# A gates stage laid out anew on VectorE and TensorE, with 20 and 48 products that nobody reads

## The chip, the cores and the metric

The kernel runs on one core of a Trainium2 chip. The metric is the device time of one execution in microseconds; a time of several runs is their median. A core has TensorE (products of matrices, results in PSUM), VectorE, ScalarE, GpSimd and SyncE, each with a queue of instructions of its own that it works off in order. Engines meet through semaphores: an instruction may wait until a semaphore has reached a value, and may raise one when it is done. Transfers between the device's memory (HBM) and the core's memory (SBUF) are issued by SyncE here, and scatters by row numbers by GpSimd. In the profile the engines are called PE, DVE, ACT, POOL and SP.

## What is computed

128 graphs of 128 nodes with 128 features go through a graph layer with a gated update, and then through a layer of eight experts of which each node uses two. Cut to what matters here:

```python
x = x + gnn(layernorm(x), adj)          # x: (128, 128, 128)
#   in gnn, behind convolution and messages:
    r = sigmoid(gi_r + gh_r)
    z = sigmoid(gi_z + gh_z)
    nn_ = tanh(gi_n + r * gh_n)
    gru = (1.0 - z) * nn_ + z * x
x = x + ffn(layernorm(x))
#   in ffn:
    probs = softmax(flat @ router_w.T)                 # 8 numbers a node
    topk_probs, topk_idx = top_k(probs, 2)
    topk_probs = topk_probs / (sum(topk_probs) + 1e-09)
    h = silu(flat @ w1[e].T) * (flat @ w3[e].T)
    out = sum over the two experts of topk_probs * (h @ w2[e].T)
```

## The kernel before, in words

The kernel has four stages. The first makes the states of every group of four graphs (512 nodes) and saves them in HBM. The second multiplies the convolution's spectra, in units that are split into a high and a low half in 16 bits (a value is carried as two such halves almost everywhere, and a product is then three: high by high, high by low, low by high). The third, the **gates stage**, is the one that is changed. The fourth runs 142 expert tiles of 256 rows.

The gates stage is a loop over 32 groups, `gates_body`, that is written out once for each engine; `gates_loop` runs eight rounds of four groups, of which five (20 groups) are a rolled loop and the others stand as straight code ahead of and behind it. An iteration `g` works at several groups at once, so that each engine always has some step to do. `st.has(-4)` guards work on group g-4. In an iteration there are:

- group g: the inverse transform of the spectra (16 products in bank 0, `conv2_ps`), 18 products of the saved states in banks 1 to 4, and the sum `ysum` on VectorE; ScalarE makes `y` and its high half `yh`, VectorE the low half `yl`, and TensorE the nine last products (`gates_ps`).
- group g-1: the gates `rt`, `zt`, `nn` (ScalarE), `rhn`, `npre`, `zd`, `gru` (VectorE), the difference `dxn` (GpSimd), and the transposes of `gru` (TensorE, bank 6).
- group g-2: `x2`, the sum with the input (VectorE), into one of four buffers `rows`; then its statistics for the second normalization (VectorE), and their power -0.5 (GpSimd).
- group g-3: the bias `nbias` of the normalization (VectorE), `xn2` (ScalarE), its transposes (TensorE, bank 5), and the low half (GpSimd).
- the router's products, `logits`, on TensorE: before, for group g-3 at the end of the iteration.
- group g-4: the routing on VectorE: the two largest of eight (`max`, `max_index`), their probabilities, the picks as zeros and ones, and from a rank product on TensorE the row that each node is sent to (`rank_of`, `slotf`, `slot`). The exponential is ScalarE's.
- group g-5: four scatters of 128 rows each by GpSimd, two ahead of `dxn` and two behind it. A buffer of `rows` is written again by `x2` four groups later, which waits for the scatters of the group that had it (semaphore `scattered`).

What sets the order is the code: each engine does its part of `gates_body` from top to bottom. `after` is a wait that rides on the next instruction, `after_apart` one that VectorE's sequencer does by itself. GpSimd's row in an iteration is scatter, scatter, `dxn`, scatter, scatter, low half, power. SyncE loads the spectra and states of later groups and issues two transposing loads of expert weights a group.

Ahead of the gates stage SyncE stores the last spectral units and loads the first back, and TensorE waits for that (`y_landed`). Behind it the totals of the rows give each expert's region, SyncE fills the ends of the regions and issues the first tiles' loads, and TensorE waits for `expert_landed`, `packed_ready` and the first tile.

Of the kernel before, what the change touches and what calls it, by code (L numbers as in the profile page):

```python
# [13 lines left out]
P = 128  # L14
GB = 4
# [66 lines left out]
def build(nc, x, adj, w_se, b_se, conv1_w, bn1_g, bn1_b, bn1_m, bn1_v, conv2_w, bn2_g, bn2_b, bn2_m, bn2_v,  # L82
# [25 lines left out]
    with ExitStack() as ctx:  # L108
# [55 lines left out]
        PICK_STEPS = 7  # L164
        SLOT_STEPS = 4
# [111 lines left out]
        lshift, lexp = [small() for _ in range(2)]  # L277
        topi = carve(GB * NE).bitcast(mybir.dt.uint32).rearrange("p (b e) -> p b e", b=GB)
        prob = small(GB * TOPK)
# [106 lines left out]
        slot_step = sem("slot_step")  # L386
# [504 lines left out]
        def _(act):  # L891
# [64 lines left out]
            def gates_body(st):  # L956
# [69 lines left out]
        def _(dve):  # L1026
# [147 lines left out]
            def gates_body(st):  # L1174
                g = st.g
                if st.has(-3):
                    p = st.side(-3)
                    after_apart(dve, ln2_power, g(-3) + 1)
                    dve.scalar_tensor_tensor(out=nbias[p], in0=mvb[p][:, :, 0], scalar=-1.0, in1=rstdb[p], op0=ALU.mult, op1=ALU.mult).then_inc(ln2_rstd, 1)
# [23 lines left out]

                n = [0]

                def step(ins):
                    n[0] += 1
                    ins.then_inc(pick_step, 1)
                    after_apart(dve, pick_step, g(-4) * PICK_STEPS + n[0])

                if st.has(-4):
                    p = st.side(-4)
# [4 lines left out]
                    step(ins)  # L1217
# [3 lines left out]
                    step(ins)  # L1221
# [4 lines left out]
                if st.has(0):  # L1226
                    after(dve, yh_ready, g(0) + 1)
                    after(dve, gates_ps, g(-1) + 1)
                    dve.tensor_tensor(yl, y, yh, ALU.subtract).then_inc(yl_ready, 1)
                if st.has(-1):  # L1230
                    after(dve, dxn_ready, g(-1) + 1)
                    after(dve, zt_ready, g(-1) + 1)
                    dve.scalar_tensor_tensor(out=zd, in0=zt, scalar=1.0, in1=dxn, op0=ALU.add, op1=ALU.mult).then_inc(zd_ready, 1)  # L1233
                    after(dve, zd_ready, g(-1) + 1)
                    after(dve, gruT_ps, g(-2) + 1)
                    dve.scalar_tensor_tensor(out=gru, in0=zd, scalar=0.5, in1=nn, op0=ALU.mult, op1=ALU.add).then_inc(gru_ready, 1)
                if st.has(-4):
                    dve.wait_ge(lexp_ready, g(-4) + 1)
                    step(dve.tensor_reduce(lsum, lexp, AX.X, ALU.add))
                    step(dve.reciprocal(lrec, lsum))  # L1240
# [127 lines left out]
        def _(pe):  # L1368
# [152 lines left out]
            def gates_body(st):  # L1521
# [39 lines left out]
                if st.has(0):  # L1561
                    after(pe, yl_ready, g(0) + 1)
                    for gate, o in ((0, 1), (1, 2), (2, 3)):
                        ins = product(bank[o][:, :], gate * 3, yh, yl, False, True)
# [116 lines left out]
```

## Time and profile before

| | us |
|---|---|
| median of 3 runs | 1306.95 |
| lowest and highest | 1306.33, 1311.88 |
| the profiled execution's own time | 1306.68 |
| its span in the profile | 1304.6 |
| TensorE busy (85% of the span) | 1108.7 |
| VectorE busy (75%) | 972.2 |
| ScalarE busy (56%) | 736.2 |
| GpSimd busy (52%) | 671.9 |

The span goes from the first to the last instruction of the profile; the time of an execution is about two microseconds longer. The rows below are of four kinds. A row of stretches gives each engine's busy time (and its instructions) in a piece of the span, the mean granted clock of TensorE as a share of 2.4 GHz (0.50 is the lower level, 1.2 GHz), the share of the transfer engines and the rate in GB/s. A row in order of time has the start, the duration, the engine, the line of the program, the operation, what it writes and reads, and in brackets the idle time ahead of it with what ended it. A row of a line gives minimum, median and maximum. Lines are those of the kernel before, in the changed kernel they stand some numbers further on.

### The profile page before, as it was taken

Reading aid. Unit: us, or ns where it says so; the run is one execution under the profiler, and the core shown is the slowest. Engines: PE = TensorE matmul, PEld = TensorE weight load, DVE = VectorE, ACT = ScalarE, POOL = GpSimd, SP = SyncE. Lnnn points to the kernel's source line nnn. Section 1 sums busy time; section 2 is a strip of 40 time slices with the busy share of each in tenths; the row PEclk is TensorE's granted clock in tenths of the full one; section 3 lists DMA queues with packets and bytes.
Section 4 is the critical chain, followed back from the end, with each engine's and each line's share of the span. In section 5 each row is a group of like instructions: output and inputs, shape, how many; then the busy total and the mean of one; then the engine's idle time right before and its main releaser. Section 6 shows DMA issues by size and latency. Waiting matters only on the chain.

```text
span 1304.6 us, 36771 instructions
## 1 busy us (share of the span) xinstructions
PE 1108.7 (85%) x9490; PEld 815.4 (62%) x9491; DVE 972.2 (75%) x3436; ACT 736.2 (56%) x1688; POOL 671.9 (52%) x761
## 2 busy tenths in 40 slices
PE   4999999889798888888878842999999849999994
PEld 2777777648554444444444431788888748888884
DVE  4688888585368877777777872788888838888884
ACT  2788887783255544545455440566666526666663
POOL 4245454106225656556565662466666626666664
PEclk9999999999899888889988865999999979999997
DMA  6966666445656555545555115997887745555451
GB/s 167 259 199 217 194 222 192 160 95 160 215 143 162 156 163 149 166 138 158 148 154 151 60 50 154 212 218 202 218 216 200 176 79 121 125 131 125 116 139 50
DMA packets 288539, 207.54 MB, mean 159 GB/s; under 512 B 149959, under 2 KB 265138, under 8 KB 288466
## 3 DMA queue, kind: packets, MB, share of 16 engines
q1 hardware_dynamic: 270962, 161.52, 47.4%
q0 software_dynamic: 17504, 45.13, 11.0%
q8 instruction: 36, 0.59, 0.2%
q14 instruction: 37, 0.30, 0.1%
HBM read 94.56 MB, written 88.67 MB: 140 GB/s over the span
## 4 chain that ended last, share of the span: by engine, by line
PE 47%; DVE 22%; issue 14%; POOL 7%; SPq 4%; ACT 2%; DMA 2%; DVEq 1%; POOLq 0%; ACTq 0%
PE bank L1617 7%; PE bank L1619 6%; PE bank L1618 6%; PE bank L1632 3%; PE bank L1631 3%; PE bank L1633 3%; POOL spare L866 3%; PE bank L1448 2%; POOL out_dram L882 2%; DVE spare L1043 2%; DVE work L1233 2%; DVE work L1192 2%; PE bank L1416 2%; DVE spare L1241 2%; PE bank L1435 2%
## 5 line engine op out<-in xcount | busy, mean ns | idle before, releaser
L1002 ACT ACTIVATE slots<-bank 128x256 f32<-128x256 f32 x426 | 162.9, 382 | 213.1 <-PE bank L1619 203.8
L1617 PE MATMUL bank<-slots,spectral 128*128 128x256 f16 x852 | 236.1, 277 | 45.9 <-DMA slots<-routed 21.7
L1322 DVE SCALAR_TENSOR_TENSOR slots<-bank,slots 128x256 f32<-128x256 f32 x426 | 179.4, 421 | 110.9 <-ACT slots L1002 109.2
L1618 PE MATMUL bank<-slots,spectral 128*128 128x256 f16 x852 | 235.0, 276 | 0.0
L1619 PE MATMUL bank<-slots,work 128*128 128x256 f16 x852 | 234.9, 276 | 0.0
L882 POOL DMA_INDIRECT joined<-work,slots x142 | 140.4, 989 | 114.0 <-issue 63.9
L882 POOL DMA_INDIRECT out_dram<-work,slots x142 | 141.4, 996 | 106.6 <-issue 58.7
L1328 DVE TENSOR_TENSOR slots<-slots 128x256 f16<-128x256 f32 x426 | 177.5, 417 | 2.3 <-issue 2.3
L1007 ACT ACTIVATE slots<-slots 128x256 f16<-128x256 f32 x426 | 174.1, 409 | 2.8 <-DVE slots L1322 2.8
L1631 PE MATMUL bank<-spectral,slots 128*128 x852 | 152.2, 219 | 4.3 <-DVE work L1343 4.2
L1633 PE MATMUL bank<-spectral,slots 128*128 x852 | 150.9, 219 | 2.0 <-issue 2.0
L1632 PE MATMUL bank<-work,slots 128*128 x852 | 151.1, 220 | 1.0 <-issue 1.0
L848 POOL DMA_INDIRECT routed<-work,spare x128 | 130.6, 1020 | 32.8 <-issue 32.5
L1617 PEld LDWEIGHTS bank<-slots,spectral 128*128 x852 | 83.6, 98 | 71.7 <-issue 54.9
L966 ACT ACTIVATE work<-work,coef 128x512 f32<-128x512 f32 x32 | 23.1, 722 | 148.6 <-DVE work L1195 148.6
L1619 PEld LDWEIGHTS bank<-slots,work 128*128 x852 | 84.3, 99 | 11.5 <-issue 0.3
L1631 PEld LDWEIGHTS bank<-spectral,slots 128*128 128x128 f16 x852 | 83.3, 98 | 9.7 <-issue 8.2
L1618 PEld LDWEIGHTS bank<-slots,spectral 128*128 x852 | 84.4, 99 | 7.2
L1343 DVE SCALAR_TENSOR_TENSOR work<-bank,work 128x128 f32<-128x128 f32 x284 | 86.0, 346 | 0.8 <-PE bank L1633 0.8
L1633 PEld LDWEIGHTS bank<-spectral,slots 128*128 128x128 f16 x852 | 83.4, 98 | 3.3 <-issue 3.3
L1515 PE MATMUL bank<-slots,gwh 128*128 128x512 f16 x192 | 85.0, 443 | 0.0
L1632 PEld LDWEIGHTS bank<-work,slots 128*128 128x128 f16 x852 | 83.2, 98 | 2.7
(258 smaller groups left out, 2898.3 us busy)
## 6 DMA issues: line engine op xcount, KB each, us to landing
saved_states<-slots SPq DMA_DIRECT2D x32, 768.0 KB, 4.7
slots<-saved_states SPq DMA_DIRECT2D x32, 768.0 KB, 4.6
work<-routed SPq DMA_DIRECT2D x71, 260.0 KB
xring<-in_x_dram SPq DMA_DIRECT2D x64, 256.0 KB, 3.1
work<-joined SPq DMA_DIRECT2D x71, 130.0 KB
conv_spectrum<-xring SPq DMA_DIRECT2D x33, 256.0 KB, 2.3
work<-in_adj_dram SPq DMA_DIRECT2D x32, 256.0 KB, 3.6
work<-conv_spectrum SPq DMA_DIRECT2D x32, 256.0 KB
```

What stands on the lines that cost most here:

```text
L848: pool.indirect_dma_start(routed, bass.IndirectOffsetOnAxis(ap=slot[p][:, b:b + 1], axis=0), rows[p][:, b, 0:ROW], None).then_inc(scattere ...
L882: pool.indirect_dma_start(to, bass.IndirectOffsetOnAxis(ap=dest[d][:, b:b + 1], axis=0), tile[l][:, b, X2:X2 + width], None).then_inc(lane ...
L1002: act.activation(act1[c], h1_of(st, 0, c), ACT.Silu, scale=1.0 / WS).then_inc(act1_ready, 1)
L1007: act.activation(hidh[st.side(off)][c], hid[c], ACT.Copy).then_inc(hidh_ready, 1)
L1322: dve.scalar_tensor_tensor(out=hid[c], in0=h3_of(st, off, c), scalar=1.0 / WS, in1=act1[c], op0=ALU.mult, op1=ALU.mult).then_inc(hid_ready, 1)
L1328: dve.tensor_tensor(hidl[s][c], hid[c], hidh[s][c], ALU.subtract).then_inc(hidl_ready, 1)
L1617: pe.matmul(o, hi[:, at], xh, start=True, stop=False)
L1618: pe.matmul(o, hi[:, at], xl, start=False, stop=False)
L1619: ins = pe.matmul(o, lo[:, at], xh, start=False, stop=True)
L1631: pe.matmul(o, hidh[s][c][:, cols], w2h[:, at], start=c == 0 and b == 0, stop=False)
L1632: pe.matmul(o, hidh[s][c][:, cols], w2l[:, at], start=False, stop=False)
L1633: ins = pe.matmul(o, hidl[s][c][:, cols], w2h[:, at], start=False, stop=c == EC - 1 and b == GT - 1)
```

## The change

On VectorE the group is laid out anew. The bias `nbias` goes from its head to behind `ysum`. The shift of all eight logits by the largest is gone: VectorE negates the largest (`negmax`), and ScalarE's exponential takes it as its bias, in four instructions. The first reciprocal and the two probabilities are gone too, since they cancel: with the sum s of the exponentials, the weight of a pick is its exponential over (e1 + e2 + 1e-9 s), and this is what `den`, `lrec` and `dinv` now hold. The steps of the routing are spread between `yl`, `zd` and `gru`, so that what a step needs is some instructions back, and one semaphore `pick_step` counts ten of them.

On TensorE the router's products go from the end of an iteration (group g-3) to behind the inverse transform of the next (the same group, now g-4). The nine products of `yl` go ahead of the rank and of the transposes of `xn2`. A helper `keep_busy` issues products of `ones` with 512 columns of weights into bank 2, which nobody reads: 20 behind the wait for the last spectral unit, 48 behind the transposes of the tile table.

```diff
+                    after(act, slots_ready, g(-5) + 1)
+                    for b in range(GB):
+                        ins = act.activation(lexp[:, b, :], top[:, b, :], ACT.Exp, bias=negmax[:, b:b + 1])
+                    ins.then_inc(lexp_ready, 1)
-                    act.activation(lexp, lshift, ACT.Exp).then_inc(lexp_ready, 1)
...
-                    dve.tensor_tensor(lshift, top, top[:, :, 0:1].to_broadcast([P, GB, NE]), ALU.subtract).then_inc(lshift_ready, 1)
+                    dve.tensor_scalar(negmax, top[:, :, 0], -1.0, None, ALU.mult).then_inc(lshift_ready, 1)
...
-                    step(dve.tensor_reduce(lsum, lexp, AX.X, ALU.add))
-                    step(dve.reciprocal(lrec, lsum))
-                    step(dve.tensor_tensor(prob, lexp[:, :, 0:TOPK], lrec.unsqueeze(2).to_broadcast([P, GB, TOPK]), ALU.mult))
-                    step(dve.scalar_tensor_tensor(out=den, in0=prob[:, :, 0], scalar=1e-9, in1=prob[:, :, 1], op0=ALU.add, op1=ALU.add))
-                    step(dve.reciprocal(dinv, den))
+                    summed = mark(dve.tensor_reduce(lsum, lexp, AX.X, ALU.add))
...
+                    second_added = mark(dve.scalar_tensor_tensor(out=den, in0=lsum, scalar=1e-9, in1=lexp[:, :, 1], op0=ALU.mult, op1=ALU.add))
...
+                    both_added = mark(dve.scalar_tensor_tensor(out=lrec, in0=den, scalar=1.0, in1=lexp[:, :, 0], op0=ALU.mult, op1=ALU.add))
+                    after_apart(dve, picks_ready, g(-4) + 1)
+                    counted = mark(dve.tensor_reduce(pickedsum, picks[p].rearrange("p b k e -> p k e b"), AX.X, ALU.add))
+                    after_apart(dve, pick_step, both_added)
+                    inverted = mark(dve.reciprocal(dinv, lrec))
+                    after(dve, rank_ps, g(-4) + 1)
+                    placed = mark(dve.tensor_tensor(rank_of, picks[p], rank, ALU.mult))
...
+            def keep_busy(products):
+
+                for _ in range(products):
+                    pe.matmul(bank[2][:, :], ones[:, :], gwh[:, 0:GB, :], start=True, stop=True)
...
             pe.wait_ge(unit_low, NW)
+            keep_busy(20)
...
+            pe.wait_ge(zt_ready, NG)
+            keep_busy(48)
             pe.wait_ge(expert_landed, (NG - 8) * 2 * 16)
```

How the instructions stand, before and now. VectorE in a group of the rolled loop, from the statistics of one iteration to the indices of the next; before, L1179 is `nbias`, L1187 `x2`, L1192 `rhn`, L1195 `npre`, L1201 `ysum`, L1216 the maxima, L1218 the shift:

```order
L1043 BN_STATS spare<-work 128x6 x4
L1047 BN_AGGR spare<-spare 128x2 x4
L1179 SCALAR_TENSOR_TENSOR spare<-spare 128x4
L1187 TENSOR_TENSOR work<-bank,xring 128x4x128
L1192 SCALAR_TENSOR_TENSOR work<-work 128x512
L1195 SCALAR_TENSOR_TENSOR work<-bank,work 128x512
L408 REGISTER_ALU
L1201 SCALAR_TENSOR_TENSOR work<-bank,coef,slots 128x512
L1216 MAX spare<-bank 128x8 x4
L408 ISA
L1218 TENSOR_TENSOR spare<-spare 128x32
L1220 MAX_INDEX spare<-spare,bank 128x8 x4
```

The same place now, where L1210 is `nbias`, L1205 `ysum`, L1215 the maxima and L1218 the negation:

```order
L1048 BN_AGGR spare<-spare 128x2 x4
L1191 TENSOR_TENSOR work<-bank,xring 128x4x128
L1196 SCALAR_TENSOR_TENSOR work<-work 128x512
L1199 SCALAR_TENSOR_TENSOR work<-bank,work 128x512
L406 REGISTER_ALU
L1205 SCALAR_TENSOR_TENSOR work<-bank,coef,slots 128x512
L1210 SCALAR_TENSOR_TENSOR spare<-spare 128x4
L1215 MAX spare<-bank 128x8 x4
L406 ISA
L1218 TENSOR_SCALAR spare<-spare 128x4
L1220 MAX_INDEX spare<-spare,bank 128x8 x4
L1225 TENSOR_TENSOR work<-work 128x512
```

`nbias` moved behind four instructions of 512 columns, and `yl` (L1225) came up directly behind the indices. Next VectorE from `gru` on, before (L1236 `gru`, L1239 to L1245 the probabilities, L1258 `rank_of`; the rows on L408 are the waits done apart):

```order
L1236 SCALAR_TENSOR_TENSOR work<-work 128x512
L1239 TENSOR_REDUCE spare<-spare 128x4
L408 REGISTER_ALU
L1240 RECIPROCAL spare<-spare 128x4
L408 REGISTER_ALU
L1241 TENSOR_TENSOR spare<-spare 128x8
L408 REGISTER_ALU
L1242 SCALAR_TENSOR_TENSOR spare<-spare 128x4
L408 REGISTER_ALU
L1243 RECIPROCAL spare<-spare 128x4
```

And now, where L1238 is `zd`, L1245 `gru`, L1251 the count of the picks and L1255 `rank_of`:

```order
L1234 TENSOR_REDUCE spare<-spare 128x4
L1238 SCALAR_TENSOR_TENSOR work<-work 128x512
L406 REGISTER_ALU
L1241 SCALAR_TENSOR_TENSOR spare<-spare 128x4
L1245 SCALAR_TENSOR_TENSOR work<-work 128x512
L406 REGISTER_ALU
L1249 SCALAR_TENSOR_TENSOR spare<-spare 128x4
L1251 TENSOR_REDUCE spare<-spare 128x16
L406 REGISTER_ALU
L1253 RECIPROCAL spare<-spare 128x4
L1255 TENSOR_TENSOR spare<-spare,bank 128x64
```

Other work moved in between the links of the chain. TensorE at the turn of an iteration, before: the last of the nine products of `yl` (L1516, L1517 on `work`), the transposes of `gru` (L1570), the router (L1576) and the next inverse transform (L1530):

```order
L1516 MATMUL bank<-work,gwh 128x512
L1517 MATMUL bank<-work,gwl 128x512
L1570 MATMUL bank<-ident,work 128x128 x4
L1576 MATMUL bank<-routerT,spare 128x8 x4
L1530 MATMUL bank<-table,work 128x128
```

And now, with the rank (L1568 to L1571), the transposes of `xn2` (L1577) and of `gru` (L1583), and the inverse transform (L1536):

```order
L1521 MATMUL bank<-work,gwh 128x512
L1522 MATMUL bank<-work,gwl 128x512
L1568 MATMUL bank<-spare,tri 128x64
L1569 MATMUL bank<-carry,ones 128x64
L1571 MATMUL bank<-spare,ones 128x48
L1571 MATMUL bank<-spare,ones 128x32
L1571 MATMUL bank<-spare,ones 128x16
L1577 MATMUL bank<-ident,work 128x128 x4
L1583 MATMUL bank<-ident,work 128x128 x4
L1536 MATMUL bank<-table,work 128x128
```

The rank and the transposes of `xn2` moved behind the nine products, and the router left the turn; it stands behind the inverse transform.

## Rows read from the trace of the kernel before

**Rows 1.** Stretches: length, busy PE, PEld, DVE, ACT, POOL; clock, transfer share, GB/s.

```profile
397.50:435.20 37.70, 31.36 (x195) 17.21 (x192) 32.23 (x135) 19.80 (x39) 23.22 (x24) 0.95 0.60 165
435.20:704.70 269.50, 225.19 (x1285) 119.33 (x1283) 206.59 (x900) 132.48 (x260) 155.88 (x160) 0.89 0.54 153
704.70:756.70 52.00, 46.35 (x249) 24.06 (x248) 42.76 (x180) 26.50 (x52) 30.75 (x32) 0.84 0.24 79
756.70:811.00 54.30, 12.57 (x65) 9.69 (x65) 26.06 (x162) 11.31 (x25) 28.50 (x29) 0.52 0.31 97
```

**Rows 2.** VectorE in order of time, one group of the rolled loop.

```profile
531.02 0.16 DVE L1179 SCALAR_TENSOR_TENSOR spare<-spare 128x4 f32<-128x4 f32 x1 [1.80 <-POOL spare L866]
531.16 0.69 DVE L1187 TENSOR_TENSOR work<-bank,xring 128x512 f32<-128x512 f32 x1
...
533.75 0.38 DVE L1216 MAX8 spare<-bank 128x8 f32<-128x8 f32 x4
534.29 1.05 DVE L1218 TENSOR_TENSOR spare<-spare 128x32 f32<-128x32 f32 x1 [0.15 <-DVE spare L1216]
...
538.21 0.18 DVE L1239 TENSOR_REDUCE spare<-spare 128x4 f32<-128x32 f32 x1
...
540.43 0.21 DVE L1258 TENSOR_TENSOR spare<-spare,bank 128x64 f32<-128x64 f16 x1
...
542.20 0.38 DVE L1047 BATCH_NORM_AGGREGATE spare<-spare 128x2 f32<-128x6 f32 x4
```

**Rows 3.** GpSimd in order of time, the same group and the start of the next.

```profile
534.02 1.27 POOL L855 TENSOR_TENSOR work<-slots,work 128x512 f32<-128x512 f32 x1 [0.58 <-ACT work L966]
535.44 0.98 POOL L848 DMA_INDIRECT routed<-work,spare  x1 [0.15 <-issue]
536.73 1.06 POOL L848 DMA_INDIRECT routed<-work,spare  x1 [0.30 <-issue]
538.32 1.15 POOL L860 TENSOR_TENSOR work<-work 128x512 f16<-128x512 f32 x1 [0.52 <-ACT work L991]
...
543.19 1.04 POOL L866 TENSOR_TENSOR spare<-spare,half 128x4 f32<-128x4 f32 x1 [0.18 <-POOL spare L864]
544.46 1.10 POOL L848 DMA_INDIRECT routed<-work,spare  x1 [0.22 <-issue]
```

**Rows 4.** VectorE in order of time, near the end of the gates stage.

```profile
778.87 0.19 DVE L1218 TENSOR_TENSOR spare<-spare 128x32 f32<-128x32 f32 x1
```

**Rows 5.** The line of the scatters, from 435.2 to 704.7 us.

```profile
DMA to landing us min/median/max: 2.6/4.5/6.7
```

**Rows 6.** TensorE in order of time, one group at a granted clock of 1.0.

```profile
636.87 0.22 PE L1530 MATMUL bank<-table,work 128*128 128x128 f16 x1
...
638.58 0.39 PE L1515 MATMUL bank<-slots,gwh 128*128 128x512 f16 x1
...
645.37 0.38 PE L1515 MATMUL bank<-work,gwh 128*128 128x512 f16 x1
...
647.31 0.60 PE L1570 MATMUL bank<-ident,work 128*128 128x128 f32 x4
649.04 1.03 PE L1576 MATMUL bank<-routerT,spare 128*128 128x8 f32 x8 [1.13 <-DVE spare L1266]
```

**Rows 7.** TensorE in order of time, the first group of the gates stage.

```profile
348.99 0.26 PE L1530 MATMUL bank<-table,work 128*128 128x128 f16 x1 [7.56 <-DMA work<-conv_spectrum]
...
351.55 0.61 PE L1515 MATMUL bank<-slots,gwh 128*128 128x512 f16 x1
...
352.38 0.63 PE L1517 MATMUL bank<-slots,gwl 128*128 128x512 f16 x1
...
356.22 0.42 PE L1517 MATMUL bank<-slots,gwl 128*128 128x512 f16 x1
```

**Rows 8.** TensorE in order of time, the first product of the expert tiles.

```profile
811.07 0.39 PE L1617 MATMUL bank<-slots,spectral 128*128 128x256 f16 x1 [18.19 <-DMA slots<-routed]
```

**Rows 9.** The chain that ended last, the first tiles: start, us, what.

```profile
807.91 1.32 SPq L732
...
841.26 5.48 DMA slots<-routed
```

More of the change, by code:

```diff
@@ L163, in build @@
         SHIFT_STEP = 7
-        PICK_STEPS = 7
-        SLOT_STEPS = 4
+        PICK_STEPS = 10
         def carver(space):
@@ L276, in build @@
         top = small()
-        lshift, lexp = [small() for _ in range(2)]
+        lexp = small()
         topi = carve(GB * NE).bitcast(mybir.dt.uint32).rearrange("p (b e) -> p b e", b=GB)
-        prob = small(GB * TOPK)
+        negmax = carve(GB)
         CLASSES = TOPK * NE
@@ L1175, in gates_body, with mark @@
                 g = st.g
[L1176 to L1179, printed above, removed]
+                marks = [0]
+                def mark(ins):
+                    marks[0] += 1
+                    ins.then_inc(pick_step, 1)
+                    return g(-4) * PICK_STEPS + marks[0]
                 if st.has(-2):
@@ L1225, in gates_body @@
                     ins.then_inc(picks_ready, 1)
[L1226 to L1229, printed above, removed]
+                    after_apart(dve, lexp_ready, g(-4) + 1)
+                    summed = mark(dve.tensor_reduce(lsum, lexp, AX.X, ALU.add))
                 if st.has(-1):
@@ L1265, in gates_body @@
+                    after_apart(dve, pick_step, placed)
+                    found = mark(dve.tensor_reduce(slotf, rank_of, AX.X, ALU.add))
+                    assert marks[0] == PICK_STEPS, marks[0]
+                if st.has(-2):
+                    ids = rows[st.lane(-2, LANES)][:, :, D2].bitcast(I32)
+                    dve.tensor_scalar(ids, ids, float(LANES * W), None, ALU.add)
+                if st.has(-4):
+                    after_apart(dve, pick_step, found)
                     dve.tensor_copy(rows[st.lane(-4, LANES)][:, :, D1].bitcast(I32), slotf[:, :, 1])
@@ L1534, in gates_body @@
                     ins.then_inc(conv2_ps, 1)
+                if st.has(-4):
+                    after(pe, xn2T_ready, g(-4) + 1)
+                    after(pe, slots_ready, g(-5) + 1)
+                    for b in range(GB):
+                        ins = pe.matmul(bank[7][:, b * NE:(b + 1) * NE], xn2T[:, b * P:(b + 1) * P], routerT[:, :], start=True, stop=True)
+                    ins.then_inc(logits_ps, 1)
+                if st.has(0):
                     after(pe, states_landed[l], (st.turn(0, LANES) + 1) * 16)
@@ L1545, in gates_body @@
                     product(bank[3][:, :], 2 * 3 + 1, mh, ml, True, False)
+                if st.has(0):
+                    after(pe, yl_ready, g(0) + 1)
+                    for gate, o in ((0, 1), (1, 2), (2, 3)):
+                        ins = product(bank[o][:, :], gate * 3, yh, yl, False, True)
+                    ins.then_inc(gates_ps, 1)
                 if st.has(-4):
@@ L1560, in gates_body @@
                     ins.then_inc(xn2T_ps, 1)
[L1561 to L1564, printed above, removed]
-                    ins.then_inc(gates_ps, 1)
                 if st.has(-1):
@@ L1571, in gates_body @@
                     ins.then_inc(gruT_ps, 1)
-                if st.has(-3):
-                    after(pe, xn2T_ready, g(-3) + 1)
-                    after(pe, slots_ready, g(-4) + 1)
-                    for b in range(GB):
-                        ins = pe.matmul(bank[7][:, b * NE:(b + 1) * NE], xn2T[:, b * P:(b + 1) * P], routerT[:, :], start=True, stop=True)
-                    ins.then_inc(logits_ps, 1)
             gates_loop(pe, gates_body, 0)
```

52 lines of the change are left out of this document (22 added, 30 removed).

## The prediction

> **What bounds the kernel now.** I read the sums by stage first [rows 1]. The gates stage is a loop over 32 groups of four graphs. From 435.2 to 704.7 us it does 20 groups in the rolled loop, 269.5 / 20 = 13.47 us each; TensorE is busy 84% of that at a mean granted clock of 0.89 and VectorE 77%, so neither share says who sets the pace. Seven groups in code written out straight, ahead of that loop and behind it, take 37.7 / 3 = 12.6 and 52.0 / 4 = 13.0 us. Everything from 811 us on, the expert tiles, is untouched and moves as a block.
>
> Next I read VectorE in order of time for one group [rows 2]; the reader is to see that it alternates between work and waits that it brings on itself. Ahead of L1179 1.80 us are idle until GpSimd's power is done: the statistics (L1047) end the group, GpSimd computes the power, and VectorE's next instruction wants the result at once. L1218 takes 1.05 us, and 0.19 us at the end of the stage, where GpSimd does no product beside it [rows 4]; in the steady group it ends when GpSimd's product L855 does (534.02 + 1.27) [rows 3]. From L1239 to L1258, the chain of probabilities, 2.22 us pass for seven instructions on four numbers a lane, since nearly each waits for the one ahead. So VectorE's own row, with these waits, is the bound.
>
> **The change part by part.** *The moved bias (nbias).* It goes from the head of VectorE's group to behind ysum, some 2.6 us later (531.16 to 533.75, where L1216 starts now). GpSimd's power, done 1.65 us after the statistics, is by then ready: the 1.80 us go, 0.1 us of its own remains in the row.
>
> *VectorE's row without waits.* From x2 (L1187) to the end of the statistics the group takes 542.58 - 531.16 = 11.42 us now [rows 2]. Add 0.1 for the bias. The shift of 32 numbers becomes a negation of 4, ahead of L855 and so without the blocked time: 1.05 - 0.19, -0.86. The picks come behind yl and no longer wait for the indices, as L1218 does for the maxima (0.15): -0.15. The chain of probabilities loses one reciprocal and one product, and its links are laid between zd, gru and the counts: 2.22 becomes some 0.56 (four at 0.1 and the pair of gates at 0.16), -1.66. Sum 8.9 us.
>
> *What it gets in exchange.* Three waits are new or stay, each priced by the rows at both ends. (a) yl has two operands in SBUF and now falls beside L855, the product for dxn: from 0 to its 1.27 us; I take a third, 0.45, since by the present distances VectorE arrives late in that product, and GpSimd, fuller than now, starts it later. (b) The rank on TensorE comes behind the nine products of yl, not ahead of them: 1.94 us [rows 6] and the rank itself lie between yl and rank_of, VectorE has some 1.9 us of other work for that time; from 0 to 1 us, I take 0.5. (c) The pair of gates may fall beside L860: from 0 to 1.15, I take a little over half, 0.65. So VectorE needs 8.9 + 1.6 = 10.5 us from x2 to the statistics; from 8.9 to 12.3 by the ends.
>
> *What is late next: the scatter.* x2 of a group writes into rows that were scattered four groups earlier, so it waits until GpSimd's last scatter of the iteration before has landed. At 13.4 us that wait is not seen. Now the loop closes over two groups: x2, VectorE's row, statistics; power; two scatters; dxn; two scatters; landing; x2. GpSimd's part from the statistics' end to the start of the fourth scatter is 0.61 (542.58 to 543.19) + 1.27 (to 544.46) + 1.29 + 1.29 + 1.42 (534.02 to 535.44) + 1.29 = 7.17 us [rows 2, 3]; a scatter lands 4.5 us after its start in this stretch (2.6 to 6.7) [rows 5]. Ring: 10.5 + 7.17 + 4.5 = 22.2 us for two groups, **11.1 us a group**. With landings of 2.6 and 6.7 it is 10.1 and 12.2; I take the median.
>
> *TensorE below that.* At full clock: inverse transform 1.71 (636.87 to 638.58), 18 products of states at 0.216 = 3.9, rank 0.25, two sets of transposes at 0.6, nine products 1.94 (645.37 to 647.31), router 1.03: 10.0 us [rows 6] (the rank's five small products have no row here, 0.25 is an estimate at 0.05 each). It stays under 11.1 and waits some 1 us for yl. The rows show that the clock falls in part of the present groups (0.89 on average); at half clock a product takes 0.427 ((356.22 - 352.38) / 9) [rows 7], so eight slow products add 1.7 us, which nearly fit in that wait: from 0 to 0.6 us a group, I take 0.
>
> The Trainium skill has a rule on the pair VectorE and GpSimd (SBUF - State Buffer, "Who interferes with whom"): a VectorE instruction with two inputs in SBUF and a GpSimd instruction that reads SBUF hold one port against each other, and the later one blocks until the first is done. L1218's 1.05 against 0.19 us agrees. By this rule (a) and (c) are real waits and the power too would hold off rhn, at most 1.0 us; without it VectorE's part would be 8.9 + 0.5 and the ring 10.5 us a group.
>
> *The exponential.* ScalarE now does it in four instructions with a bias each, some 0.4 us more than one of 0.23; it lies ahead of xn2 in ScalarE's row, which is idle half the time (132.48 of 269.50 us busy) [rows 1]: nothing.
>
> *The 20 products.* They start when the last spectral unit is split, some 1 to 2 us behind its last product (348.99 - 7.56 = 341.4), and take 20 x 0.216 = 4.3 us at full clock, so they end ahead of 348.99, when the first inverse transform's data land. Today TensorE idles 7.56 us there and works at half clock until 356.22 [rows 7]: the first transform takes 2.56 (348.99 to 351.55) instead of 1.71 us and eleven products 0.427 instead of 0.216: 0.85 + 11 x 0.21 = 3.2 us on the path of group 0, which TensorE bounds. Between 0 (clock falls all the same) and 3.2; I take 3.2.
>
> *The 48 products.* They fill 48 x 0.216 = 10.4 to 48 x 0.427 = 20.5 us of the 18.19 us in which TensorE waits for the first tile [rows 8]. What the first tiles wait for there is the issue of their loads by SyncE, one after the other until 841 us [rows 9]; a faster TensorE finds no data. From +2.3 us (all at half clock, 2.3 past the first tile) to -3; I take 0, hidden by those loads.
>
> **The sum.** 20 x (13.47 - 11.1) = 47.5; seven straight groups 37.7 + 52.0 - 7 x 11.1 = 12.0; start 3.2: 62.7 us. The profiled execution took 1306.68 us for a span of 1304.6, so 2.1 us lie around it; 1306.68 - 62.7 = 1244.0. The median of the runs is 0.3 us above that execution: **1244 us**.
>
> **The rivals.** *TensorE becomes the bound:* scatters land early and the ring is not felt. For it: the shortest landing is 2.6 us. Period 10.0: 20 x 3.47 + (89.7 - 70) + 3.2 = 92 us, 1215 us. *Blocking and landing eat more:* the waits come back in new places and the denser loop makes scatters land later, 12.2 us a group: 20 x 1.27 + (89.7 - 85.4) + 3.2 = 33 us, 1274 us. For it: landings up to 6.7 us, and prices (a) to (c) that reach 3.4 us. *The wait only moves:* the power or the scatter holds x2 as long as the power held the bias, and the row's savings go into the wait, 13.3 us: 1300 to 1305 us. Against it: 4.5 us of VectorE's waits go in the sum above and 1.6 come back. *Slower:* TensorE stays at the low clock through the whole loop, as it does from 756.7 us on (0.52) [rows 1]. A group would take 27 x 0.427 + 2.56 + 2.5 = 16.6 us; it decides from about 17 slow products a group on (10.0 + 17 x 0.21 = 13.6), and costs 20 x 3.1 + 7 x 3.8 = +89 us, 1396 us. Against it: the loop gets denser, and today's looser one holds 0.89. *The products don't hold the clock:* only 3.2 us, inside the forecast's own range.
>
> **How the numbers follow.** Forecast 56% (1230 to 1262), TensorE as the bound 14%, more blocking 22%, wait only moved 5%, slower 3%. A difference under 0.5%, 6.5 us, can't be told from none here. The range of 1218 to 1274 takes in the landing's bounds and half of each neighbouring rival. Faster by over 0.5%: 0.93; the same 0.04; slower 0.03.
>
> **What would show it.** Right: no idle time ahead of nbias; L855 and L860 beside blocked VectorE instructions with other names; x2 waiting for a scatter that lands; a period near 11.1 us; TensorE idle ahead of yl's products; clock 1.0 in the first transform; first tile as far behind the last slots as now. Wrong: x2 starting right behind the statistics, a router that waits, or TensorE busy without a gap.

## The result and the profile after

The kernel before took 1306.64 us in these runs, the changed one 1269.72 us (median of four, 1266.23 to 1274.59): the ratio is 0.9713, 95% interval 0.9671 to 0.9755. I had said 1244. So 36.9 of the forecast 62.7 us came.

The profiled execution of the changed kernel took 1274.59 us for a span of 1272.8, so 31.8 us less span than before. By stage: the first inverse transform starts 2.6 us later (351.55 against 348.99), from there to the first tile 425.6 us pass instead of 462.1 (36.4 less), and the tiles to the end take 2.1 us more. Everything happened in the gates stage.

The stretches of the changed kernel, with the columns of [rows 1]: straight groups; the rolled loop but for its last groups; those and the straight groups behind them; the wait for the tiles.

```profile
396.60:433.50 36.90, 32.50 (x200) 18.62 (x200) 30.03 (x132) 21.54 (x48) 25.04 (x25) 0.91 0.64 169
435.00:665.00 230.00, 195.87 (x1214) 107.87 (x1213) 207.20 (x838) 136.82 (x304) 156.86 (x152) 0.96 0.59 170
665.00:752.00 87.00, 61.40 (x357) 36.53 (x355) 69.41 (x332) 47.35 (x111) 63.11 (x62) 0.81 0.27 86
752.00:777.00 25.00, 13.60 (x58) 5.92 (x58) 6.82 (x46) 2.36 (x6) 6.78 (x8) 0.77 0.47 147
```

In the loop VectorE is busy 207.20 of 230 us, 90% instead of 77%. What a group takes is read from GpSimd's power, which comes once a group. First and last of 17 in the loop, GpSimd in order of time:

```profile
446.01 1.56 POOL L864 TENSOR_TENSOR spare<-spare,half 128x4 f32<-128x4 f32 x1 [0.18 <-POOL spare L862]
...
640.64 1.46 POOL L864 TENSOR_TENSOR spare<-spare,half 128x4 f32<-128x4 f32 x1 [0.18 <-POOL spare L862]
```

194.63 us for 16 groups: **12.16 us a group**, 13.47 before, 11.1 forecast. Groups of 11.6 to 11.9 and of 12.4 to 12.8 us alternate (one took 13.4). Two groups of VectorE in order of time (they answer [rows 2]):

```profile
543.47 0.66 DVE L1191 TENSOR_TENSOR work<-bank,xring 128x512 f32<-128x512 f32 x1
544.05 0.68 DVE L1196 SCALAR_TENSOR_TENSOR work<-work 128x512 f32<-128x512 f32 x1
...
546.03 0.15 DVE L1210 SCALAR_TENSOR_TENSOR spare<-spare 128x4 f32<-128x4 f32 x1
546.10 0.38 DVE L1215 MAX8 spare<-bank 128x8 f32<-128x8 f32 x4
546.64 0.26 DVE L1218 TENSOR_SCALAR spare<-spare 128x4 f32<-128x4 f32 x1 [0.16 <-DVE spare L1215]
...
547.52 0.69 DVE L1225 TENSOR_TENSOR work<-work 128x512 f16<-128x512 f32 x1
548.13 1.54 DVE L1230 TENSOR_TENSOR spare<-enum,spare 128x32 f16<-128x32 f32 x2
...
551.67 1.59 DVE L1258 SCALAR_TENSOR_TENSOR work<-spare 128x4 f32<-128x4 f32 x2
...
554.80 0.38 DVE L1048 BATCH_NORM_AGGREGATE spare<-spare 128x2 f32<-128x6 f32 x4
555.80 0.69 DVE L1191 TENSOR_TENSOR work<-bank,xring 128x512 f32<-128x512 f32 x1 [0.62 <-DMA routed<-work,spare]
...
559.00 1.74 DVE L1218 TENSOR_SCALAR spare<-spare 128x4 f32<-128x4 f32 x1 [0.16 <-DVE spare L1215]
...
564.22 0.22 DVE L1255 TENSOR_TENSOR spare<-spare,bank 128x64 f32<-128x64 f16 x1 [0.30 <-PE bank L1571]
564.43 1.18 DVE L1258 SCALAR_TENSOR_TENSOR work<-spare 128x4 f32<-128x4 f32 x2
...
567.16 0.38 DVE L1048 BATCH_NORM_AGGREGATE spare<-spare 128x2 f32<-128x6 f32 x4
```

GpSimd beside it (answers [rows 3]; L853 is dxn, L858 the low half of xn2, L846 the scatters):

```profile
544.17 1.46 POOL L864 TENSOR_TENSOR spare<-spare,half 128x4 f32<-128x4 f32 x1 [0.18 <-POOL spare L862]
...
548.23 1.28 POOL L853 TENSOR_TENSOR work<-slots,work 128x512 f32<-128x512 f32 x1
...
550.97 0.99 POOL L846 DMA_INDIRECT routed<-work,spare  x1 [0.31 <-issue]
551.97 1.18 POOL L858 TENSOR_TENSOR work<-work 128x512 f16<-128x512 f32 x1
...
558.44 0.96 POOL L846 DMA_INDIRECT routed<-work,spare  x1 [0.30 <-issue]
559.43 1.27 POOL L853 TENSOR_TENSOR work<-slots,work 128x512 f32<-128x512 f32 x1
...
564.36 1.16 POOL L858 TENSOR_TENSOR work<-work 128x512 f16<-128x512 f32 x1 [0.72 <-ACT work L992]
```

The bias (L1210) has no idle time ahead of it any more: that part did what it should. Then the reader sees four tiny instructions that take over 1 us, and each ends with a product of GpSimd, to within 0.2 us: the picks at 548.13 with dxn, the gates at 551.67 and 564.43 with xn2's low half, the negation at 559.00 with dxn (559.43 + 1.27 = 560.70). And x2 at 555.80 waits for the landing of the scatter that was issued at 550.97, 4.83 us before. The groups of lines, from 435 to 665 us (count, busy time, mean of one in ns, idle time ahead and its cause):

```profile
L1258 DVE SCALAR_TENSOR_TENSOR work<-spare 128x4 f32<-128x4 f32 x38 | 24.4, 682 | 0.4
L1218 DVE TENSOR_SCALAR spare<-spare 128x4 f32<-128x4 f32 x19 | 18.3, 963 | 3.0 <-DVE spare L1215 3.0
L1230 DVE TENSOR_TENSOR spare<-enum,spare 128x32 f16<-128x32 f32 x38 | 16.6, 475 | 0.0
L1191 DVE TENSOR_TENSOR work<-bank,xring 128x512 f32<-128x512 f32 x20 | 13.6, 682 | 9.3 <-DMA routed<-work,spare 9.3
L1225 DVE TENSOR_TENSOR work<-work 128x512 f16<-128x512 f32 x19 | 12.9, 678 | 1.1
L1255 DVE TENSOR_TENSOR spare<-spare,bank 128x64 f32<-128x64 f16 x19 | 3.9, 206 | 5.5 <-PE bank L1571 5.5
```

What is over the time of the same instruction when it stands alone (0.16 the gates, 0.17 the negation, 0.18 the picks, 0.68 yl) is time in which GpSimd holds VectorE: 2 x 0.52 + 0.79 + 2 x 0.30 = **2.4 us a group**. Before it was 1.35 by the same reckoning, at two lines (0.19 and 0.16 alone):

```profile
L1218 DVE TENSOR_TENSOR spare<-spare 128x32 f32<-128x32 f32 x17 | 18.2, 1070 | 2.6 <-DVE spare L1216 2.6
L1241 DVE TENSOR_TENSOR spare<-spare 128x8 f32<-128x8 f32 x17 | 10.8, 633 | 2.6 <-DVE spare L1240 2.6
```

To the 2.4 us come 9.3 / 20 = 0.47 us of waiting for a landing and 0.3 for the rank.

Two theories stood against each other. **Lock:** VectorE's own row (11.7 us from x2 at 543.47 to the end of the statistics at 555.18) is the bound, and it is long because of the 2.4 us. **Ring:** x2 waiting for the landing sets the pace, over two groups, and VectorE's waits are a consequence. A third, that TensorE and its waits for yl set it, had less for it.

### The profile page after: what moved, and what is told of

It is laid out like the page before. It is cut to its first block, busy times and chain, and to the rows that moved or that the text cites. A ratio compares the mean times of both kernels' runs of the same rounds, so it can differ in the third digit from the quotient of the medians.

```text
span 1272.8 us, 37021 instructions
## 1 busy us (share of the span) xinstructions
PE 1105.0 (87%) x9558; PEld 820.3 (64%) x9559; DVE 977.9 (77%) x3404; ACT 755.6 (59%) x1784; POOL 687.8 (54%) x761
## 4 chain that ended last, share of the span: by engine, by line
PE 56%; issue 13%; DVE 11%; DMA 8%; POOL 7%; ACT 2%; SPq 2%; DVEq 0%; POOLq 0%; ACTq 0%
PE bank L1626 7%; PE bank L1628 6%; PE bank L1627 6%; DMA routed<-work,spare 4%; PE bank L1641 3%; PE bank L1640 3%; PE bank L1642 3%; PE bank L1448 3%; POOL routed L846 2%; PE bank L1520 2%; PE bank L1522 2%; PE bank L1521 2%; PE bank L1416 2%; PE bank L1435 2%; PE bank L1431 2%
## 5 line engine op out<-in xcount | busy, mean ns | idle before, releaser
L846 POOL DMA_INDIRECT routed<-work,spare x128 | 139.4, 1089 | 33.0 <-issue 32.8
L1520 PE MATMUL bank<-slots,gwh 128*128 128x512 f16 x192 | 76.4, 398 | 1.8 <-DVE work L1199 1.6
```

The lines of the kernel that those rows point to most:

```text
L846: pool.indirect_dma_start(routed, bass.IndirectOffsetOnAxis(ap=slot[p][:, b:b + 1], axis=0), rows[p][:, b, 0:ROW], None).then_inc(scattere ...
```

## The experiments

All ratios below are to the kernel before, with 95% intervals. "Group" is the time from power to power, read as above inside 440 to 645 us.

**The changed kernel again.** 

> The changed kernel itself, as the yardstick for the next three on one chip. Every theory expects 1266 to 1272 us, a ratio of about 0.971 to the kernel before.

1268.19 us, ratio 0.971 (0.9696 to 0.9723).

**The moved bias alone,** on the kernel before:

```diff
-                if st.has(-3):
-                    p = st.side(-3)
-                    after_apart(dve, ln2_power, g(-3) + 1)
-                    dve.scalar_tensor_tensor(out=nbias[p], ...)
                 if st.has(-2):
...
                     dve.scalar_tensor_tensor(out=ysum, ...)
+                if st.has(-3):
+                    p = st.side(-3)
+                    after_apart(dve, ln2_power, g(-3) + 1)
+                    dve.scalar_tensor_tensor(out=nbias[p], ...)
```

> The kernel before with one edit: the bias of the second layer norm (nbias) is moved from the head of VectorE's row to behind ysum, everything else is left as it was. The lock theory (VectorE's own row of 11.7 us is the bound, because GpSimd holds it for 2.4 us a group at the steps that the re-laid router chain has put beside GpSimd's work) expects that this one move brings most of the gain: the wait of 2.0 us at the head goes, and what is left of the row, with the steps of the chain where they were, takes 11.6 to 12.0 us a group, so 1266 to 1275 us. The theory that the whole re-laying is needed (the row of before loses 1.0 us and more to semaphore handshakes of the chain) expects about half of it, 1285 to 1290 us. The theory that the wait is only moved expects 1300 to 1305 us.

1293.58 us, 0.9895 (0.988 to 0.991), 13.11 us a group: a third of the gain. That lies between two theories: the one that needs the whole re-laying had half of it (1285 to 1290), the one in which the wait is only moved had almost nothing (1300 to 1305). VectorE in that kernel:

```profile
542.18 1.85 DVE L1202 SCALAR_TENSOR_TENSOR spare<-spare 128x4 f32<-128x4 f32 x1
...
555.59 1.97 DVE L1218 TENSOR_TENSOR spare<-spare 128x32 f32<-128x32 f32 x1 [0.15 <-DVE spare L1216]
```

In one group the bias itself lies beside dxn and takes 1.85 us, in the next the subtraction of the maxima takes 1.97. The groups of lines give 0.18 (bias) + 0.60 (L1218) + 0.79 (picks) + 0.90 (the quotient L1241) = 2.5 us held a group, 1.1 more than before. So of the 1.8 us of waiting that went, 1.1 came back as held time, and 0.3 as waits for the landing (4.0 us in 18 groups) and for TensorE (2.1); the rest of the gain needs the re-laid chain.

**Without the 20 products, and without the 48** (each line taken out):

```diff
-            keep_busy(20)
```

```diff
-            keep_busy(48)
```

> The changed kernel without the 20 unused products ahead of the first inverse transform. By the trace the first group gained 1.6 us (7.2 against 8.8 us from the first transform to the first product on yl), so taking the products out costs 1 to 2 us: 1268 to 1272 us. My forecast's term of 3.2 us would give 1272 to 1274 us. If the gain came from the order of the first group and not from the clock, nothing changes (1266 to 1270 us); if the products only fill 4.5 us that TensorE then lacks, it is 1 to 2 us faster.

> The changed kernel without the 48 unused products ahead of the first tile. In the trace they run from 759.2 to 771.5 us, then TensorE waits 5.7 us for the landing of the slots, and the first products of the tile are at half clock again: they neither delay the first tile nor bring the clock, so no difference, within 1 us of the changed kernel. If they do hold the clock up for the first tiles, it is 2 to 4 us slower without them; if their reads of memory slow the copies that the first tile waits for, it is faster.

Without the 20: 1271.61 us, 0.9736 (0.9715 to 0.9756), 3.4 us over the yardstick; the intervals overlap, so the trace has to carry it. TensorE in order of time, the yardstick first:

```profile
343.47 4.49 PE L1456 MATMUL bank<-gwh,ones 128*128 128x512 f16 x20 [1.42 <-DVE xring L1170]
349.51 0.23 PE L1536 MATMUL bank<-table,work 128*128 128x128 f16 x1 [1.55 <-DMA work<-conv_spectrum]
...
355.13 0.38 PE L1520 MATMUL bank<-work,gwh 128*128 128x512 f16 x1
```

and without the products:

```profile
348.08 0.27 PE L1535 MATMUL bank<-table,work 128*128 128x128 f16 x1 [7.42 <-DMA work<-conv_spectrum]
...
350.65 0.61 PE L1520 MATMUL bank<-slots,gwh 128*128 128x512 f16 x1
...
356.98 0.38 PE L1520 MATMUL bank<-work,gwh 128*128 128x512 f16 x1
```

From the first transform to the first product on yl: 5.62 us with the 20, 8.90 without (8.78 before). That is 3.3 us. The products fill a gap that is there in any case, since the transform's data land at the same distance. The medians don't confirm the size: in this profiled execution the loop's groups take 12.26 us against the yardstick's 12.13, some 2.5 us over 20 groups that products ahead of the loop don't explain.

Without the 48: 1274.09 us, 0.9732 (0.9715 to 0.975), but its runs spread from 1269.53 to 1281.72. The first 20 us of tiles show a mean granted clock of 0.77 without them and 0.85 with; in both the first tile waits for its slots, 34.5 us behind the last power without them and 34.0 with. But 3 us of the difference arise ahead of the 48 products (from the first power to the last it is 370.3 us instead of 367.1). Between nothing and 6 us: not settled.

**GpSimd's two products cut short,** each alone; the rest of the product is left out:

```diff
-pool.tensor_tensor(r16[:, :, P:2 * P], xn2, r16[:, :, 0:P], ALU.subtract)
+pool.tensor_tensor(r16[:, :, P:P + 8], xn2[:, :, 0:8], r16[:, :, 0:8], ALU.subtract)
```

```diff
-pool.tensor_tensor(dxn, xT[st.lane(-1, LANES)], nn, ALU.subtract)
+pool.tensor_tensor(dxn[:, 0:32], xT[st.lane(-1, LANES)][:, 0:32], nn[:, 0:32], ALU.subtract)
```

> The changed kernel, with GpSimd's low product of the normalized rows (xn2l, 1.16 us over 4 x 128 columns) made over 8 of the 128 columns of a graph; the rest of the low halves is left out. It holds VectorE's pair of gates for 1.04 us a group. The lock theory (VectorE's row of 11.7 us and its 0.4 of waits are the pace): the 1.04 go straight off VectorE's row, until the ring (x2, VectorE's row, statistics, power, scatters, landing; 11.9 us now) is shorter too by the same row: 12.16 falls to 11.1 to 11.4 us, 20 us and more off, 1244 to 1250 us. The ring theory (x2 is held by the landing of the rows, whatever VectorE does): half of it, 11.6 us, about 1257 us. The TensorE theory (products wait for yl, then everything waits for TensorE's 10.0 us of work and its waits): no change, 1266 to 1269 us.

> The changed kernel, with GpSimd's subtraction dxn (1.27 us over 512 columns) made over 32 of the 512 columns; the rest is left out. It holds VectorE's negation (0.79 us a group) and picks (0.59 us), and it stands between the second and third of the four scatters, so it is 1.2 us of the ring too. The lock theory: 1.38 us off VectorE's row, a period of 10.8 to 11.2 us, 1235 to 1245 us, unless the scatters hold the negation as well, then about 11.4 us (1250 us). The ring theory: half of 1.4 + 1.2, also 1.3 us a group, 10.9 us, 1240 us. The two agree here, and the run tells what a scatter alone does to the negation: it stays near 0.17 us if only dxn holds it, and at 0.5 us or more if the scatters do.

Short low half: 1255.71 us, 0.9612 (0.9579 to 0.9644), 11.53 us a group. Short dxn: 1250.58, 0.9525 (0.9456 to 0.9595); its executions lie far apart (1233.81 to 1253.08), so I read only the held instructions from it. Lines of the first kernel:

```profile
L1218 DVE TENSOR_SCALAR spare<-spare 128x4 f32<-128x4 f32 x18 | 26.4, 1464 | 2.8 <-DVE spare L1215 2.8
L1191 DVE TENSOR_TENSOR work<-bank,xring 128x512 f32<-128x512 f32 x17 | 11.8, 692 | 11.2 <-DMA routed<-work,spare 10.6 <-issue 0.5
L1258 DVE SCALAR_TENSOR_TENSOR work<-spare 128x4 f32<-128x4 f32 x34 | 4.7, 181 | 0.0
```

and of the second:

```profile
L1265 DVE TENSOR_SCALAR work<-work 128x4 int32<-128x4 int32 x17 | 12.0, 707 | 0.0
L1218 DVE TENSOR_SCALAR spare<-spare 128x4 f32<-128x4 f32 x17 | 3.6, 212 | 2.7 <-DVE spare L1215 2.7
```

That GpSimd's products cause the held time is thereby shown: with the low half short the gates fall from 682 to 181 ns, with dxn short the negation falls from 963 to 212 (in that kernel it mostly lies in the gap behind the second scatter). But the time that is taken away partly goes over to the next instruction beside the other product: the negation grows to 1464, or the row numbers (L1265) from 155 to 707 ns. The first kernel loses 1.0 us of held time net and 0.63 us a group, and x2 waits for landings even more (0.62 us a group): neither the lock alone (1.0) nor the ring alone (0.5), and nearer to the ring, which had 11.6 us a group and about 1257. The third theory is out: it expected no change here (1266 to 1269).

**No negation:** the exponentials are taken of the raw top logits, which leaves the quotient as it is but no longer guards against large logits.

```diff
-                    for b in range(GB):
-                        ins = act.activation(lexp[:, b, :], top[:, b, :], ACT.Exp, bias=negmax[:, b:b + 1])
-                    ins.then_inc(lexp_ready, 1)
+                    act.activation(lexp, top, ACT.Exp).then_inc(lexp_ready, 1)
...
-                    dve.tensor_scalar(negmax, top[:, :, 0], -1.0, None, ALU.mult).then_inc(lshift_ready, 1)
```

> The changed kernel without the negation of the four maxima: the exponentials are taken of the raw top logits in one instruction of ScalarE, without the shift by the maximum (the quotient is the same). The lock theory: the negation's 0.96 us and its handshake of 0.16 go, but the instruction behind it, the search for indices, reads the same kind of operand from PSUM and is not held; what is left of dxn then meets the picks more often, so 0.4 to 0.8 us a group, 1252 to 1260 us. The ring theory: half of that, 1258 to 1264 us. If any VectorE instruction at this place is held by the scatter in the same way, the index search grows by 0.8 us and nothing is gained.

1257.53 us, 0.9622 (0.9599 to 0.9645), 11.91 us a group. dxn now holds yl, the instruction behind the search for indices (1427 ns instead of 678).

**Eight row buffers, and their control.** The eight buffers take x2's wait for the landing away. They need the loop unrolled eight times, so the unrolling alone was run too. The buffers lie in another part of the core's memory (`spectral`).

```diff
-            pipeline(eng, body, NG, start, NG + 6, LANES, 2)
+            pipeline(eng, body, NG, start, NG + 6, 2 * LANES, 2)
```

```diff
-        rows = [carve(GB * ROW).rearrange("p (b c) -> p b c", b=GB) for _ in range(LANES)]
+        rows = [carve(GB * ROW).rearrange("p (b c) -> p b c", b=GB) for _ in range(ROWL)]
...
-                    after(dve, scattered[l], st.turn(-2, LANES) * GB * 16)
+                    rl = st.lane(-2, ROWL)
+                    after(dve, scattered[rl], st.turn(-2, ROWL) * GB * 16)
```

> The changed kernel with eight row buffers instead of four, so that x2 waits for a scatter of eight groups ago and the landing of the rows leaves the ring; for that the loop is unrolled eight times and most groups stand as straight code. Only the waits ahead of x2 (9.3 us in 20 groups, 0.48 a group) can go by this alone, since VectorE's row itself takes 11.7 us. Lock theory: about 11.7 us instead of 12.16, some 9 us off, 1258 to 1262 us, with blocked time as before (2.4 us). Ring theory: x2's wait was what let TensorE run dry and its clock fall, so the 0.27 of waiting for the rank goes as well, 11.4 us, 1251 to 1256 us. TensorE theory: nothing, 1266 to 1270 us. Straight code may cost instruction loads that no run here has shown: slower than the changed kernel would be that.

> The control for the run with eight row buffers: the changed kernel with its four buffers, and only the loop re-laid as it was there (unrolled eight times, groups 16 to 23 in the loop, all others as straight code). If the buffers brought that run's 26 us (the ring), the groups stay at 12.0 to 12.2 us and only the two long groups at the loop's ends (about 2 us each) can go: 1262 to 1268 us. If the straight code brought it, 11.3 us a group and about 1242 us.

Unrolling alone: 1262.33 us, 0.9656 (0.9621 to 0.9691), 11.87 us a group; x2 still waits 9.9 us in 17 groups. Eight buffers: **1242.05 us, 0.9519 (0.948 to 0.9558)**, 11.29 us a group, every one the same. Lines of the latter:

```profile
L1228 DVE TENSOR_TENSOR work<-work 128x512 f16<-128x512 f32 x18 | 34.3, 1904 | 4.6 <-ACT work L972 4.6
L1261 DVE SCALAR_TENSOR_TENSOR spectral<-spare 128x4 f32<-128x4 f32 x34 | 21.9, 684 | 0.0
L1194 DVE TENSOR_TENSOR spectral<-bank,xring 128x512 f32<-128x512 f32 x18 | 11.9, 659 | 0.0
```

x2 (here L1194) waits for nothing, and the pace settles: dxn meets yl (L1228) in every group and holds it 1.2 us, the low half holds the gates 1.05. So against the unrolled control the buffers brought 0.58 us a group, just what x2 had waited there (9.9 / 17 = 0.58): the landing did hold the pace. The straight code brought the rest, about 6 us; what in it did so isn't shown.

**The gates and their like behind the statistics,** alone and with the eight buffers, and without the negation as well. The carry, the row numbers and the casts go there with them:

```diff
-                    after_apart(dve, pick_step, inverted)
-                    for k, at in enumerate((G1, G2)):
-                        dve.scalar_tensor_tensor(out=r[:, :, at], ...)
-                    mark(dve.tensor_tensor(carry[:, :, :], carry[:, :, :], pickedsum, ALU.add))
...
                     stats(lambda b: r[:, b, X2:X2 + P], bn6b, mvb[p], ln2_step, g(-2), ln2_stats)
+                if st.has(-4):
+                    after_apart(dve, pick_step, inverted)
+                    for k, at in enumerate((G1, G2)):
+                        dve.scalar_tensor_tensor(out=r4[:, :, at], ...)
+                    mark(dve.tensor_tensor(carry[:, :, :], carry[:, :, :], pickedsum, ALU.add))
...
-                    after(pe, slots_ready, g(-5) + 1)
+                    after(pe, pick_step, g(-5) * PICK_STEPS + PICK_STEPS - 2)
```

> The changed kernel with the pair of gate multiplications, the carry, the row numbers and the two casts moved behind the statistics at the end of VectorE's row, where GpSimd waits for VectorE and so holds nothing; TensorE's router product waits for the read of the rank instead of for the slots. Nothing is left out. Lock theory: the pair's 1.04 us of blocking goes and GpSimd gets its statistics 1.6 us earlier: 11.1 us a group, about 20 us off, 1245 to 1250 us. Ring theory: the ring over two groups loses 1.04 + 0.6, so 0.8 a group, 11.35 us, 1250 to 1254 us. If the blocking only goes over to whatever VectorE does beside xn2's low half (the run with the short product shows the negation growing by 0.5 us), 11.6 us, 1255 to 1259 us.

> Both of the two before. Lock theory: VectorE's row without the pair's blocking and without waits, 10.7 us a group: 1238 to 1243 us, and what the two give is the sum of what each gives. Ring theory: more than the sum of both, down to TensorE's 10.0 to 10.4 us, 1232 to 1240 us. If VectorE's hold only goes over to the next step, 11.2 us, 1248 us.

> Both of these and, beside them, no negation (the exponentials are taken of the raw top logits). It takes a further 0.96 us and one handshake of 0.16 from VectorE's row, but dxn then holds yl by 0.75 us, as the run without the negation showed, and yl is what TensorE waits for. Lock theory: 10.5 us a group, 1233 to 1240 us. If TensorE's 10.0 us and its waits for yl are the floor, 10.4 to 10.8 us and no gain over the run before it.

| kernel | us | ratio (95%) | group, us | held, us | wait for landing, us |
|---|---|---|---|---|---|
| before | 1306.4 | 1 | 13.47 | 1.35 | 0 |
| changed | 1268.2 | 0.971 (0.9696 to 0.9723) | 12.16 | 2.4 | 0.47 |
| unrolled | 1262.3 | 0.9656 (0.9621 to 0.9691) | 11.87 | 2.0 | 0.58 |
| eight buffers | 1242.1 | 0.9519 (0.948 to 0.9558) | 11.29 | 2.3 | 0 |
| late gates | 1240.7 | 0.9495 (0.946 to 0.953) | 11.22 | 1.2 | 0.63 |
| both | 1218.0 | 0.9318 (0.9284 to 0.9353) | 10.53 | 1.8 | 0 |
| both, no negation | 1198.8 | 0.9165 (0.9129 to 0.9201) | 9.89 | 0.8 | 0 |

The late gates gave more than the forecast of the lock theory at full price (1245 to 1250): the gates stand at 163 ns, nothing took their place beside the low half, and GpSimd gets its statistics earlier. The negation beside dxn grew meanwhile, from 963 to 1399 ns. Late gates and buffers together give 50 us, of which the unrolling is some 6; alone they give 27 and 26. So they nearly add up, as the lock theory says, and the ring theory's "more than the sum" isn't there. In time, the three kernels with eight buffers beat every theory that was put down for them: 1242 where the lowest was 1251, 1218 where it was 1232, 1199 where it was 1233. The straight code explains some 6 us of each; the rest stays open, though the sums behind those times count the 20 groups of the loop, and with eight buffers nearly all groups run at one pace. The last kernel seems to be at another bound; its stretch from 435 to 635 us (columns of [rows 1]):

```profile
435.00:635.00 200.00, 195.47 (x1297) 112.10 (x1298) 183.20 (x867) 130.30 (x262) 168.91 (x163) 1.00 0.76 208
```

TensorE is busy 195.47 of 200 us at a granted clock of 1.00, in a group of 9.89 us, close to the 10.0 us that the prediction added up for it. So TensorE is the likely floor there; no run shortens its work to show it.

## Why the prediction was right or wrong

- **The bias.** Right that the wait in front of it goes (no idle time at L1210). Alone it is worth 0.4 us a group (13.11), since held time grows by 1.1.
- **"A negation of 4, ahead of L855 and so without the blocked time: -0.86."** This is the step that failed. The negation does start ahead of dxn, in every second group of the loop by only 0.33 to 0.43 us, and is held to dxn's end all the same: 0.79 us on average, from 0.1 in one group (0.26 at 546.64) to 1.6 in the next (1.74 at 559.00).
- **Prices (a) and (c).** (a) named yl as the one beside dxn. In the loop of the changed kernel yl is never held (692 ns at most); the negation and the picks are, together 1.4 us instead of the 0.45 that I took. In the even pace of the eight buffers it is yl, with 1.22 us: the place was right there, the third of 1.27 was too little. (c) is 1.04 instead of 0.65. Together 2.4 us where I had 1.1: 1.3 us more on VectorE's row.
- **(b), the rank:** 0.3 us, I had 0.5.
- **The chain before.** Of the 2.22 us that I read as links waiting for each other, 0.47 were GpSimd's hold already: the quotient L1241 takes 633 ns on average, and in the group of [rows 2] its 0.62 us end with L860.
- **The row and the ring.** 8.9 + 2.4 + 0.3 = 11.6, and the trace has 11.7 us from x2 to the statistics, where I had 10.5. In every second group x2 waits for the landing, and there the ring closes without a gap. From one such x2 (531.85) to the next (555.80) it is 11.71 for the row, 7.41 for GpSimd's part and 4.83 for the landing. Over the eight waits of the loop the landing takes 5.1 us on average (4.83 to 5.33; 4.5 forecast) and GpSimd's part 7.4 (7.17 forecast): (11.8 + 7.4 + 5.1) / 2 = 12.15 us, the measured pace. The ring was the right mechanism, and its terms were too small: of the 1.06 us a group above 11.1, VectorE's row makes up 0.6, the landing 0.3, GpSimd's part 0.1. VectorE's row alone is almost as long: with the ring gone and the loop straight a group takes 11.29.
- **The sum.** In the profiled execution, whose span fell by 31.8 us, 30.9 of the 62.7 are missing: 21 in the loop, 20 x (12.16 - 11.1); 3.5 in the other groups, which gave 8.5 instead of 12.0; 1.6 at the start; 2.6 ahead of the gates stage and 2.1 in the tiles, which I had as unchanged. The rival "blocking and landing eat more" had 12.2 us a group and 1274 us: it is what happened, with the blocking as the larger of its two causes. The measured 1269.72 lies inside my range of 1218 to 1274 only because that took in half of this rival.
- **The 20 products:** 3.2 forecast, 3.3 in the yardstick's trace. In the first profiled execution of the changed kernel they gave 1.6 only, so the forecast was met in one execution and halved in another; the medians (3.4, with overlapping intervals) don't decide it.
- **The 48 products:** 0 forecast, between 0 and 6 by the run without them.
- **TensorE below that,** 10.0 us: the fastest kernel, with TensorE busy almost throughout, takes 9.89. In the changed kernel it idles ahead of yl's products as forecast (29.2 us in 230), and is at a clock of 0.96.

On the shared port the Trainium skill (SBUF — State Buffer, "Who interferes with whom") says that the later of the two engines waits for the whole of the other's instruction. The trace agrees in both directions: the picks at 548.13 end with dxn, and the power at 544.17 takes 1.46 instead of 1.04 us beside rhn (544.05). By the starts in the profile the negation doesn't fit: at 559.00 it is ahead of dxn (559.43), and it is the one that waits. The same section of the Trainium skill lets a tensor_scalar, under conditions on its operands, take the pair of ports; the negation, with one tensor as its input, is held like the rest (963 ns against 212 once dxn is short).

## What to carry to other kernels

When two engines hold each other up, don't price one collision: list every instruction of the one that can fall into the other's busy stretch, because time taken away in one place moves all that follows and the hold goes over to the next in line. Better than shortening the held instruction is a place where the other engine waits for this one anyway: here the steps behind the statistics, for 27 us. And where two bounds are almost tied, measure with one of them removed, and with a control for what the removal brings along: of 1.0 us of held time that the short low half took away, 0.63 us a group came.

## What the runs showed of the hardware that I hadn't expected

- A negation of four numbers a lane can take 1.95 us, longer than dxn (1.27), against 0.17 alone. With late gates and eight buffers it does so in every group (1.94 to 1.95). VectorE there:

```profile
551.47 1.95 DVE L1221 TENSOR_SCALAR spare<-spare 128x4 f32<-128x4 f32 x1
```

and GpSimd beside it:

```profile
551.12 0.96 POOL L848 DMA_INDIRECT routed<-spectral,spare  x1 [0.30 <-issue]
552.11 1.27 POOL L855 TENSOR_TENSOR work<-slots,work 128x512 f32<-128x512 f32 x1
```

  It starts while GpSimd issues the second scatter and ends with dxn behind it (552.11 + 1.27 = 553.38; 551.47 + 1.95 = 553.42). The other traces bound this. Every negation of the gates stage that starts 0.32 to 0.68 us ahead of a whole dxn is held to dxn's end (1.99 us at 458.33 in the unrolled kernel, with dxn at 459.01). Of those that start 0.69 to 1.6 us ahead none is (0.17 us at 600.68 there, with dxn at 601.43); they take at most 0.27 us, where they fall into the end of the first scatter. With dxn short, three negations start 0.33 to 0.49 us ahead of it; they take 0.17 to 0.40 us and end no later than the scatter. So in these traces the issue of a scatter costs a negation up to some 0.2 us, and the rest of the hold is dxn's, which gets in ahead of an instruction that started before it. Why it does isn't shown.
- GpSimd's power, which works on four numbers, is held too: 1.46 to 1.59 us instead of 1.04 in every second group. It is part of the ring.
- In the first profiled execution the clock fell again 1.8 us after the first transform had started at full clock (products 0.43 us apart until 356.29, 0.22 behind it), with the 20 products ahead of it as in the yardstick, where it did not fall. The difference between these two executions isn't explained here.
